# Front products on heads and remainders, and routing moved into the front of an attention and expert kernel

## What was changed

Each operand of the latent and shared products is split into a head (rounded to float32r) and a remainder, and three float32r products replace one in F32. ScalarE writes the heads of x out of PSUM, VectorE the remainders; VectorE splits the shared weights in two parts, GpSimd makes the remainder of the latent weights. The router's products go to four strips of one bank, early, and a product with a doubled identity both turns and adds them. Counting of tokens by expert and the choice of tiles move ahead into the front. Values are still written by VectorE, from one bank.

```diff
-                nc.vector.tensor_copy(x_t[:, 1, hf * HALF:(hf + 1) * HALF], ps[:, 2 * hf + 1, :]).then_inc(xt_ready_v, 1)
+            for c in range(2):
+                for k in range(KH):
+                    dve.wait_ge(x_head_ready, 2 * c + k + 1)
+                    nc.vector.tensor_tensor(x_low[:, k, c * HALF:(c + 1) * HALF], ps[:, 2 * c + k, :], x_head[c][:, k, :].bitcast(F32),
+                                            ALU.subtract).then_inc(x_low_ready, 1)
...
+            def split_shared(a):
+                for w in range(2):
+                    head = sgu_head[w][:, a:a + 2, :, :]
+                    nc.vector.tensor_copy(head, sgu_rows(sgu, w, a)).then_inc(sgu_heads, 1)
+                    dve.wait_ge(sgu_heads, a + w + 1)
+                    nc.vector.tensor_tensor(sgu_rows(sgu_low, w, a), sgu_rows(sgu, w, a), head.bitcast(F32), ALU.subtract).then_inc(sgu_lows, 1)
+
+            dve.wait_ge(sgu_in, 16)
+            split_shared(0)
...
+            split_shared(2)
...
+            def front_pair(n):
+                row_max(n, n // 16, n % 16)
+                row_max(n + 1, n // 16, n % 16 + 1)
+            for n in range(0, 10, 2):
+                front_pair(n)
+            dve.wait_ge(lg_psum, 4)
...
             v_out(6)
             v_out(7)
+            front_pair(20)
+            dve.wait_ge(rank_step, 1 + NT)
+            route(nc.vector.tensor_tensor(cmp3, passed[:, NT, :].unsqueeze(2).to_broadcast([P, E, E]), steps_128, ALU.is_gt))
...
+            front_pair(22)
...
+            nc.vector.tensor_scalar(tile_exp_i[:, :], tile_exp, float(E - 1), None, ALU.min).then_inc(start_ready, 1)
+            front_pair(24)
...
             shared_unit(4)
-            low(0)
-            low(1)
-            shared_unit(5)
-            low(2)
-            low(3)
...
             for t in range(NT):
                 rank(nc.gpsimd.tensor_tensor(passed[:, t + 1, :], passed[:, t, :], ranks[:, 1, t, :], ALU.add))
+            shared_unit(5)
+            low(0)
+            low(1)
             shared_unit(6)
             shared_unit(7)
+            low(2)
+            low(3)
...
-                last = pe.matmul(ps[:, SHARED_BANKS[n], :], sgu[:, k, w * F + fc:(w + 1) * F:KF], x_t[:, k, c * HALF:(c + 1) * HALF],
-                                 start=(k == 0), stop=(k == KH - 1))
+                bank, head = ps[:, SHARED_BANKS[n], :], sgu_head[w][:, fc, k, :]
+                pe.matmul(bank, head, x_head[c][:, k, :], start=(k == 0), stop=False)
+                pe.matmul(bank, head, x_low[:, k, c * HALF:(c + 1) * HALF], start=False, stop=False)
+                last = pe.matmul(bank, sgu_low[:, k, w * F + fc * P:w * F + (fc + 1) * P], x_head[c][:, k, :], start=False, stop=(k == KH - 1))
...
+            def router_products():
+                pe.wait_ge(turned_ready, 1)
+                pe.wait_ge(router_ready, 1)
+                for low in range(2):
+                    for c in range(2):
+                        for k in range(KH):
+                            row = STRIP * (2 * c + k)
+                            part = x_low[:, k, c * HALF:(c + 1) * HALF] if low else x_head[c][:, k, :]
+                            last = pe.matmul(ps[row:row + STRIP, 6, :], router_strips[:, k, :], part.bitcast(F32), start=(low == 0), stop=(low == 1))
```

More of the change, by code:

```diff
@@ L129, in build_kernel @@
         probs = sb("probs", [P, 2, GH, HALF])
+        work_at = (nc.sbuf_base + 31) // 32 * 32
         work = sb("work", [P, 6 * T])
         hid = sb("hid", [P, KF, T])
+        den_at = (nc.sbuf_base + 31) // 32 * 32
         den = sb("den", [P, 4, HALF])
@@ L182, in build_kernel @@
         lat = temp(T)
-        logit_t = words(STACKS_AT + (NG - 1) * STACK, T)
+        logit_t = words(STACKS_AT + (NG - 1) * STACK, HALF)
         lat_wt = temp(KH * P).rearrange("p (k n) -> p k n", k=KH)
+        lat_parts_at = arena_at + 4 * at
+        temp(2 * KH * P)
+        lat_parts = nc.alloc_sbuf_tensor_at("lat_parts", [P, 2, KH, P], F32R, offset=lat_parts_at)
         up_wt = temp(2 * P)
@@ L189, in build_kernel @@
         router_t = temp(KH * E).rearrange("p (k e) -> p k e", k=KH)
+        router_strips = temp(KH * STRIP).rearrange("p (k e) -> p k e", k=KH)
+        both_k = temp(2 * E).rearrange("p (c e) -> p c e", c=2)
         te = "p (t e) -> p t e"
@@ L210, in build_kernel @@
         attn = work[:, 4 * T:6 * T].rearrange("p (r t) -> p r t", r=2)
-        x_t = work[:, 4 * T:6 * T].rearrange("p (k t) -> p k t", k=KH)
         sgu = work[:, 2 * T:4 * T].rearrange("p (k n) -> p k n", k=KH)
+        x_head = [nc.alloc_sbuf_tensor_at(f"x_head{c}", [P, KH, HALF], F32R, offset=(resid_at, den_at + 4 * T)[c]) for c in range(2)]
+        x_low = nc.alloc_sbuf_tensor_at("x_low", [P, KH, T], F32R, offset=work_at + 4 * 4 * T)
+        gate_head = nc.alloc_sbuf_tensor_at("gate_head", [P, KF, KH, P], F32R, offset=resid_at + 4 * T)
+        up_head = nc.alloc_sbuf_tensor_at("up_head", [P, KF, KH, P], F32R, offset=den_at)
+        sgu_head = (gate_head, up_head)
+        sgu_low = nc.alloc_sbuf_tensor_at("sgu_low", [P, KH, GU], F32R, offset=work_at + 4 * 2 * T)
         xn = work[:, 0:2 * T].rearrange("p (t d) -> p t d", t=NT)
@@ L221, in build_kernel @@
         gathered = xn
+        zeros = hid[:, 3, HALF:HALF + H]
         probs_w = probs[:, :, :, :].rearrange("p a j t -> p (a j t)")
@@ L263, in build_kernel @@
         v_psum, v_ready = sem("v_psum"), sem("v_ready")
+        lat_head_ready, lat_low_ready = sem("lat_head_ready"), sem("lat_low_ready")
+        x_head_ready, x_low_ready = sem("x_head_ready"), sem("x_low_ready")
+        sgu_heads, sgu_lows = sem("sgu_heads"), sem("sgu_lows")
+        router_set, router_ready, both_k_ready = sem("router_set"), sem("router_ready"), sem("both_k_ready")
         lgt_psum, lgt_ready, lg_psum, lg_ready = sem("lgt_psum"), sem("lgt_ready"), sem("lg_psum"), sem("lg_ready")
@@ L301, in turn_bank, with sgu_rows @@
             return 5 if isinstance(i, int) and i == 0 else 2
+        def sgu_rows(of, w, a):
+            return of[:, :, w * F:(w + 1) * F].rearrange("p k (c n) -> p c k n", c=KF)[:, a:a + 2]
         def expert_of(eng, i):
@@ L330, in _ @@
                 sp.dma_start(sin_t[lo:lo + SIDE, :], rope_s[SIDE - lo:P - lo, :]).then_inc(rope_in, 16)
+            sp.dma_start(v_wt, v_w).then_inc(vw_in, 16)
+            sp.dma_start(v_bias, v_b.partition_broadcast(P)).then_inc(vw_in, 16)
             sp.wait_ge(ones_ready, 2)
@@ L382, in _ @@
             load_q(1, 1)
-            store_parts(4, 1)
             negmax_load(0, 0, 0)
-            for n in range(5, 8):
+            negmax_load(1, 0, 1)
+            for n in range(4, 8):
                 store_parts(n, 1)
@@ L442, in _, with latents @@
             act.dma_start(resid[:, 6:8, :], x_dram[:, 6:8, :]).then_inc(x_in[3], 16)
-            act.dma_start(v_wt, v_w).then_inc(vw_in, 16)
-            act.dma_start(v_bias, v_b.partition_broadcast(P)).then_inc(vw_in, 16)
             act.wait_ge(half_set, 1)
             nc.scalar.activation(esc[:, :], minus_half[:, :], ACT.Silu).then_inc(tables_in, 1)
[L449 to L452, removed]
+            act.wait_ge(latw_in, 16)
+            nc.scalar.copy(lat_parts[:, 0, :, :], lat_wt).then_inc(lat_head_ready, 1)
             for c in range(2):
+                for k in range(KH):
+                    act.wait_ge(xt_psum, 2 * c + k + 1)
+                    nc.scalar.copy(x_head[c][:, k, :], ps[:, 2 * c + k, :]).then_inc(x_head_ready, 1)
+            def latents(c):
                 act.wait_ge(lat_psum, c + 1)
@@ L456, in _ @@
                                      bias=lat_bias[:, 0:1]).then_inc(lat_ready, 1)
+            act.wait_ge(latb_in, 16)
+            latents(0)
+            latents(1)
             act.wait_ge(upw_in, 32)
@@ L493, in _ @@
             act.wait_ge(turned_in, 64)
-            shared_unit(0)
+            gate_out(0)
+            up_out(0)
             turned_copy(0)
             turned_copy(1)
+            gate_out(1)
+            act.wait_ge(lgt_psum, 1)
+            nc.scalar.copy(logit_t, ps[:, 6, :]).then_inc(lgt_ready, 1)
             turned_copy(2)
             turned_copy(3)
[L499 to L504, removed]
+            up_out(1)
+            gate_out(2)
+            up_out(2)
+            gate_out(3)
+            up_out(3)
+            gate_out(4)
+            up_out(4)
             high(0)
             high(1)
-            shared_unit(5)
+            gate_out(5)
+            up_out(5)
             high(2)
@@ L536, in exps @@
                                          scale=HD ** -0.5).then_inc(ring_read, 1)
-                    if j == 0 and step == 1:
-                        late_up(6)
-                    if j == GH - 1 and step == 1:
+                    if j == GH - 1 and step == 0:
                         late_up(7)
@@ L550, in _ @@
             nc.scalar.activation(esc[:, :], top, ACT.Exp, scale=-1.0).then_inc(esc_ready, 1)
+            late_up(6)
```

(149 more changed lines are left out.)

44 lines of the change are left out of this document (19 added, 25 removed).

## What the kernel has to compute

```python
xn = layernorm(x)                                   # x: 1024 x 256
q_lat, kv_lat = xn @ Wq_down.T + bq, xn @ Wkv_down.T + bkv      # 64 wide
q_half, k_half = q_lat @ Wq_up.T + ..., kv_lat @ Wk_up.T + ...  # 128 wide
q = concat([q_half, rotary(q_half)]); k = concat([k_half, rotary(k_half)])
v = kv_lat @ Wv_up.T + bv
attn = softmax(q @ k.T / sqrt(16)) @ v              # by head, then @ Wo.T + bo
logits = xn @ router_w.T                            # 8 experts, top 1
xr = xn * sigmoid(top logit)
routed = (up * silu(gate)) @ down_proj[e]           # gate, up = xr @ gate_up_proj[e]
shared = (silu(xn @ shared_gate) * (xn @ shared_up)) @ shared_down
out = x + attn + shared + routed
```

## Baseline

| what | us |
|---|---|
| median of 3 runs | 339.63 (339.54 to 342.29) |
| the profiled execution, its span | 338.1, 336.3 |
| TensorE matmul busy | 321.4 |
| VectorE busy | 250.5 |
| ScalarE busy | 216.7 |
| GpSimd busy | 147.1 |
| first maximum starts | 25.54 |
| first score for the exponential (L1234) | 68.75 |
| VectorE's routing steps L757 to L764 | 75.62 to 78.5 |
| last maximum ends | 204.5 |

### Profiler output for the unedited kernel

How to read it: one execution, slowest core, us unless ns; L and a number is a source line. 1 busy time by engine, 2 the same in 40 slices (tenths; PEclk the granted TensorE clock), 3 DMA queues, 4 the chain that set the end, 5 groups by cost and what they waited for, 6 DMA issues and landing times.

```text
span 336.3 us, 6109 instructions
## 1 busy us (share of the span) xinstructions
PE 321.4 (96%) x2016; PEld 176.2 (52%) x2017; DVE 250.5 (74%) x311; ACT 216.7 (64%) x359; POOL 147.1 (44%) x144
## 2 busy tenths in 40 slices
PE   6899999979999999999999999999997999999994
PEld 2464465533343333333333332227885888888882
DVE  6456489988999999899999997466973665756123
ACT  1384213266888888888889889996674666675200
POOL 7207974516874040250704004334958653543062
PEclk9999999999999999999999999999999999999999
DMA  7933907349290495400022000845111111111044
GB/s 208 289 120 135 178 10 246 85 158 188 51 251 18 157 423 186 179 3 1 2 92 99 4 1 3 312 174 156 31 49 38 55 47 47 58 43 40 20 114 148
DMA packets 19591, 37.14 MB, mean 110 GB/s; under 512 B 4421, under 2 KB 11973, under 8 KB 18405
## 3 DMA queue, kind: packets, MB, share of 16 engines
q1 hardware_dynamic: 15312, 30.03, 28.3%
q0 software_dynamic: 1264, 4.06, 4.1%
q10 hardware_dynamic: 2992, 2.75, 2.7%
HBM read 26.39 MB, written 10.22 MB: 109 GB/s over the span
## 4 chain that ended last, share of the span: by engine, by line
PE 77%; DVE 8%; issue 6%; POOL 4%; DMA 2%; ACT 1%; ACTq 1%; POOLq 1%; DVEq 0%
PE ps L1242 20%; PE ps L1234 20%; PE ps L1076 7%; PE ps L1350 6%; PE ps L1139 5%; DVE negmax L659 4%; PE ps L1335 4%; PE ps L1337 3%; PE ps L1332 3%; POOL work L1038 2%; PE ps L1344 1%; DMA work<-sorted_y,dest_i 1%; PE ps L1118 1%; PE ps L1302 1%; PE ps L1063 1%
## 5 line engine op out<-in xcount | busy, mean ns | idle before, releaser
L659 DVE TENSOR_REDUCE negmax<-ps 128x1 f32<-128x1024 f32 x128 | 152.8, 1220 | 20.0 <-PE ps L1139 19.6
L1139 PE MATMUL ps<-stacks 48*128 48x512 f32 x256 | 85.4, 445 | 2.3 <-DVE negmax L659 2.2
L1234 PE MATMUL ps<-stacks 50*128 50x512 f32 x256 | 84.8, 449 | 0.4 <-ACT probs L529 0.4
L535 ACT ACTIVATE probs<-ps 128x512 f32<-128x512 f32 x136 | 73.4, 598 | 13.1 <-PE ps L1234 9.7
L1234 PEld LDWEIGHTS ps<-stacks 50*128 50x128 f32 x256 | 35.8, 184 | 57.3 <-ACT probs L535 26.9
L1242 PE MATMUL ps<-probs,v_ones 128*32 128x256 f32 (+1 forms) x568 | 51.8, 436 | 0.0
L1013 POOL TENSOR_TENSOR staged<-arena,staged 128x1024 fp32r<-128x1024 f32 x15 | 36.5, 2436 | 30.5 <-ACT staged L563 30.5
L1139 PEld LDWEIGHTS ps<-stacks 48*128 48x128 f32 x256 | 35.3, 184 | 14.2 <-DVE negmax L659 9.9
L535 ACT ACTIVATE resid<-ps 128x512 f32<-128x512 f32 x68 | 36.9, 599 | 7.5 <-PE ps L1234 6.6
L563 ACT CAST staged<-arena 128x1024 fp32r x30 | 31.2, 1045 | 13.7 <-PE ps L1337 13.6
L1076 PE MATMUL ps<-work 128*128 128x512 f32 x64 | 33.4, 639 | 1.0 <-ACT probs L517 0.9
(11 more groups left out here) (148 smaller groups left out, 412.7 us busy)
## 6 DMA issues: line engine op xcount, KB each, us to landing
arena<-gate_up SPq DMA_DIRECT2D x8, 1024.0 KB, 6.7
arena<-down SPq DMA_DIRECT2D x8, 512.0 KB, 7.9
parts_k<-parts SPq DMA_DIRECT2D x8, 256.0 KB
parts_q<-parts SPq DMA_DIRECT2D x8, 256.0 KB
sorted_x<-den POOLq DMA_DIRECT2D x1, 1920.0 KB, 8.4
tile_x<-sorted_x SPq DMA_DIRECT2D x15, 128.0 KB, 2.0
sorted_y<-probs ACTq DMA_DIRECT2D x15, 128.0 KB, 1.7
stacks<-parts_k SPq DMA_DIRECT2D x6, 256.0 KB, 4.4
```

Of the source, the lines that this page charges most:

```text
L535: nc.scalar.activation(probs_of[step % 3][:, j, :], ps[:, ring_bank(e), :], ACT.Exp, scale=HD ** -0.5).then_inc(ring_read, 1)
L659: nc.vector.tensor_reduce(negmax[:, c, side, 4 * jj + qt:4 * jj + qt + 1], ps[:, 2 + 2 * (i % 2):4 + 2 * (i % 2), :], AX.XY, ALU.max, nega ...
L1139: last = pe.matmul(ps[:, 2 + 2 * (n % 2) + kh, :], q_stack[rows, g, c, jj, qt * P:(qt + 1) * P], k_stack[rows, g, jj, kh * HALF:(kh + 1) * ...
L1234: pe.matmul(ps[:, ring_bank(e), :], k_stack[rows, g, j % SLOTS, kt * P:(kt + 1) * P], q_stack[rows, g, c, j % SLOTS, :], start=True, stop= ...
```

## Forecast, written ahead of the run

VectorE was taken to bound the part with the 128 row maxima; first maximum 2 us earlier, 5.1 us idle recovered and 0.5 us from routing made 7.6 us, so 339.6 - 7.6 = 332.0 us, range 328.5 to 336.0.

## Timing with the edit

New time over old: 1.033, so slower.

The changed kernel takes 351.32 us (median, 349.95 to 353.8) against 339.59 us: a ratio of 1.033, 95% interval 1.0274 to 1.0386. It is 3.3% slower, where 332.0 us was forecast. Its profiled execution took 350.47 us, with a span of 348.7 us (336.3 before) and a mean granted TensorE clock of 0.956.

A forecast was written before the change was run, and what follows sets the result against it.

The forecast's parts named there:

- The later stages keep their length: Behind the front: attention, experts and output follow the last maximum and take as long as before, so the early gain reaches the end.
- the price of a pass: Latent and shared products on TensorE: one head or remainder pass takes 0.23 us, six passes for a pair 1.38 us.
- the saving: TensorE in the front: 0.33 us less for each of 32 products, about 10 us of TensorE work.
- The router's products, forecast at about half: Router in the front: its eight narrow products, lying in four strips, should cost about half as much.
- The front's gain: Front and early loop: first maximum earlier, VectorE idle time recovered and routing moved out of the loop, together 7.6 us.
- The idle time from the first maximum on: VectorE from 27 to 73 us: of 9.3 us idle, 4.2 us remains and 5.1 us is recovered.
- each bare pair: Pairs without routing or value work beside them: handing banks over still idles VectorE some 0.6 us each, about seven pairs.
- VectorE's own work: Loop: routing out of it moves VectorE work without removing it, and gives perhaps 0.5 us more.
- The first maximum, forecast 2 us earlier: End of the projections: new splits fall where VectorE waited 3.99 us, so the first maximum comes about 2 us earlier.
- TensorE was not full before: Three stretches from 27 to 73 us: VectorE idles 5.0, 2.6 and 1.7 us because TensorE is full.
- The feared way to the slower side: Routing in the front: VectorE waits 11 us for GpSimd's prefix sums, kernel takes 343 us; slower had chance 0.04.

## Looking back

### Why the prediction was wrong

**The main cause: one load moved ahead in SyncE's list.** The 128 maxima come in eight halves of 16. After each half its negated maxima are cut (split into head and remainder), turned by VectorE and loaded by SyncE into the stacks, from which the second product of the scores is made. The change puts the load of half 1 (the second) ahead of the stores of the heads' parts of groups 2 and 3. SyncE takes its list in order and waits at that load until VectorE has turned those maxima, at 80.3 us. The stores, done by about 70 us before, then run from 85.5 to 97 us; the loads of the stacks are issued until 117.1 us in place of 96.7; the maxima of half 2 are loaded behind them, and TensorE stands 5.76 us for them from 120.9 us on. The prediction's diff and sum left out SyncE's list altogether. What shows the cause: the kernel before with this order alone takes 356.1 to 363.3 us (ratio 1.052) and shows the same two stalls, VectorE waiting 4.3 us for GpSimd and 5.8 us for the late maxima; and the changed kernel with this one load put back behind the stores takes 340.6 to 347.6 us (ratio 1.004, from 1.033; median 344.5 us, from 351.3). Put back, the load ran from 80.1 us, no later than in the changed kernel, so its place ahead had gained nothing.

**"The later stages keep their length" is the step that failed.** The forecast let all behind the front take as long as before. From the end of the 32nd maximum to the end of the last took 121.3 us before (83.26 to 204.54) and 138.4 us after (79.63 to 218.02): 17.1 us more. The two maxima of the kernel before, then those of the changed kernel:

```profile
82.03 1.23 DVE L659 TENSOR_REDUCE negmax<-ps 128x1 f32<-128x1024 f32 x1 [0.92 <-PE ps L1139]
...
203.32 1.22 DVE L659 TENSOR_REDUCE negmax<-ps 128x1 f32<-128x1024 f32 x1 [0.81 <-PE ps L1139]
```

```profile
78.40 1.23 DVE L711 TENSOR_REDUCE negmax<-ps 128x1 f32<-128x1024 f32 x1 [1.78 <-PE ps L1207]
...
216.79 1.23 DVE L711 TENSOR_REDUCE negmax<-ps 128x1 f32<-128x1024 f32 x1 [0.81 <-PE ps L1207]
```

Of VectorE's idle time from 103.7 to 131.8 us, also 17.1 us, 5.1 us are VectorE's wait for GpSimd, 6.7 us the wait for the late maxima, and the other 5.3 us fall where TensorE's granted clock is 0.50 and a maximum comes every 2.16 us; the prediction put nothing down for the clock either. With 3.6 us gained by the 32nd maximum and 1.1 behind the last, this makes the 12.4 us between the profiled spans (336.3 and 348.7). The same stretch took 139.5 us in the kernel before with SyncE's order alone, 134.0 in the profiled run with the load put back (345.9 us), and 128.6 in that with both stalls mended (339.5 us).

**The wait for GpSimd is a second stall.** GpSimd cuts the maxima of half 2 only after the scatter of the sorted rows has landed. It waits 7.85 us for it in the changed kernel and 1.53 us before. SyncE's transfers are the cause as far as one run shows it: in the kernel before, with only SyncE's order changed, the scatter is issued at the same times to 0.1 us, and the wait is 6.87 us. Their mere presence is not enough, though: in the kernel before loads of SyncE run from 89.8 to 96.7 us, beside the scatter, and it waits 1.53 us. With the load put back the wait was still 6.84 us; the stacks' loads are then issued from 85.6 to 97 us. Which of these transfers hold the scatter up was not tried. The Trainium skill, "DMA: Bandwidth & Descriptors", section "Issuing engines are not separate DMA queues", says that transfers started by different engines run on the same 16 DMA engines and interleave, which fits these waits. Moving GpSimd's wait alone takes the stall away and saves nothing clear (348.2 to 352.0 us): the late list on SyncE then holds TensorE for 7.01 us. With both mended the four runs took 332.1 to 339.8 us.

**The products: the price of a pass was right, the saving half of what was forecast.** Three float32r passes for one F32 product were priced at 0.23 us each, a pair of products at 1.38 us against 2.04 us, which made about 10 us over 32 products. The chain of the changed kernel shows a pair, and the first pass of the next:

```profile
24.34 0.23 PE ps L1138
...
25.48 0.23 PE ps L1140
...
27.23 0.42 PE ps L1138
```

Six passes take 1.36 us from 24.34 to 25.70 us, but the first pass of the next pair, which follows products of another form, takes 0.42 us, and that pair 1.59 us (27.23 to 28.82). In these two places a pair took 1.72 and 2.04 us before, so 0.36 and 0.45 us are saved and not 0.66. Added up from TensorE's timeline, from the start of each run of them to the start of what follows, the 32 products take 31.6 us before and 26.5 after, some of the latter at a granted clock below 1.00: 5 us less. The router's products, forecast at about half, took 3.6 us before and 1.9 after. The Trainium skill, "FP8 and Floating Point Precision", section "TensorE Precision Notes", says that true FP32 takes four passes; at 0.23 us four would be 0.92 us, and the F32 product took 0.86 to 1.02 us, which agrees roughly.

**The front's gain: half the size.** Forecast were 7.6 us; by the end of the 32nd maximum it is 3.6 us (83.26 against 79.63). The idle time from the first maximum on fell from 10.7 to 6.8 us, 3.9 us, where 5.1 were forecast (0.6 us for each bare pair was right), and VectorE's own work by 0.6 us (0.5 forecast). The first maximum, forecast 2 us earlier, starts 0.87 us later (26.41 against 25.54). There the granted clock was 0.50 from 12 to 14 us. In the changed kernel with SyncE's old order put back, which alters nothing as early as this, the clock stayed at 1.00 and the first maximum started at 24.76 us:

```profile
24.76 2.36 DVE L712 TENSOR_REDUCE negmax<-ps 128x1 f32<-128x1024 f32 x2 [1.49 <-PE ps L1208]
```

So of the 2.9 us between forecast and measurement the clock made about 1.7; the remaining 1.2 were a gain put too high, since even at full clock the first maximum comes only 0.8 us earlier. In the stretch from 55 to 73 us, moreover, TensorE was not full before, as the forecast read it, but busy for 16.45 of 18 us.

**The feared way to the slower side did not happen.** VectorE was to wait 11 us for GpSimd's prefix sums; they end at 60.1 us and VectorE takes them up at 62.5 us without a wait.

**What stays open.** With both stalls gone one run took 332.1 us, the forecast to 0.1 us, at a mean granted clock of 0.988; the three at 0.965 to 0.969 took 337.9 to 339.8 us. That agreement is luck as far as is known: no trace of that run was kept, and the terms measured elsewhere are not those of the forecast. What brings the clock down in the changed kernel was not found. It is not its products alone: in the kernel before, with only SyncE's order changed, the clock fell to 0.50 behind its stalls, and one run of the unchanged kernel before took 345.8 us at 0.967, where its other runs had 0.982 to 0.995. But five of six profiles with the new front show a fall between 72 and 80 us, and four a fall between 36 and 44 us, while the two profiles with the old front show none there; so the new products, or their new order, stay possible as causes of those falls, untested.

### What to carry to other kernels

A queue that waits in order is part of the critical path even if its engine computes nothing: for each transfer moved ahead, ask when its own wait ends and what stands behind it in the list, and follow that to the last consumer, here 40 us later. A diff that regroups arithmetic and also reorders transfers should be priced as two changes. And when a stall is removed, look at the next wait at the same spot before believing the sum: here the load put back alone brought the ratio from 1.033 to 1.004, GpSimd's wait moved alone next to nothing (1.028), and both together 332.1 to 339.8 us against 351.3.

### What was not expected of the hardware

The granted clock goes between 1.00 and 0.50 (2.4 and 1.2 GHz) and stays at the lower level while TensorE is busy throughout. In the changed kernel TensorE stood 4.37 us up to 110.13 us, and the clock was 0.50 from 110 to 120 us with TensorE busy nearly all of it. But it also fell to 0.50 at 76 us in the kernel with both stalls mended, after waits of only 0.23 and 0.29 us in the five microseconds before, and stayed there until 96 us with TensorE busy 10 of 10 us from 80 us on. And the same front code fell early in one run and not in another: TensorE was idle just before its first turning of xn for 1.88 us in a run whose clock then fell to 0.50, and for 2.38 us in one whose clock stayed at 1.00. At 0.50 one maximum takes 2.16 us from start to start in place of about 1.2 us, because TensorE, not VectorE, then sets the pace; at 1.00 TensorE is busy for 119.89 of 120 us in the loop of the kernel before, so it had little room to lose. From 16 to 20 us at the lower level cost some 7 to 9 us, as much as the whole forecast gain.
